# A small first load, key weights in two loads, and context rounded by halves in a one-layer perceiver kernel

### Which function is being tuned?

```python
def reference(x, ctx_1024, ...):           # x: 8 x 64 x 256, ctx_1024: 8 x 1601 x 256, fp32
    # cross attention, 16 heads of 16: queries from the normed x, keys and values from the context
    x = x + _L0_xattn_ref(_layernorm(x, axis=-1), ctx_1024, ctx_1024, Wq, bq, Wk, bk, Wv, bv, Wo, bo)
    # a global latent attention and a local grouped one over the 64 rows, each with its rms norm
    x = x + _L0_attn_ref(_layernorm(x, axis=-1), norm1_w, norm2_w, ...)
    # router over 8 experts, the top one weighs
    x = x + _L0_ffn_ref(_layernorm(x, axis=-1), router_w, router_b, expert_w, expert_b)
    return x

def _L0_xattn_ref(q, k, v, Wq, bq, Wk, bk, Wv, bv, Wo, bo):
    qh, kh, vh = _split_heads(q @ Wq + bq), _split_heads(k @ Wk + bk), _split_heads(v @ Wv + bv)
    attn = softmax(einsum('bhsd,bhtd->bhst', qh, kh) / sqrt(16))
    return merge(einsum('bhst,bhtd->bhsd', attn, vh)) @ Wo + bo
```

### What was edited?

A new input `opening` holds x (64 rows), a 64x64 identity and one epsilon column, 82 KB. It is loaded first, in place of the first 399 columns of the table (128 rows, 199.5 KB). The rest of these columns but x (identity, head mask, epsilons, query and key biases, 143 columns, 71.5 KB) is loaded behind the key weights; the table's x goes with the late constants. The key weights are laid out by output half and loaded in two loads of 128 KB, each with its own semaphore; VectorE rounds and splits half 0, then forms the context's remainder, then does half 1. ScalarE rounds each context part in two activations, one for each feature half, with a semaphore each. Sixteen warming matmuls become thirteen, and three behind the turn of x become two.

```diff
-            sp.dma_start(const[:, 0:C_FIRST], io["table"][:, 0:C_FIRST]).then_inc(first_loaded, 16)
+            sp.dma_start(opening[:], io["opening"]).then_inc(first_loaded, 16)
             load_context(0)
-            sp.dma_start(wk[:].rearrange("p c n -> p (c n)"), io["wk"]).then_inc(wk_loaded, 16)
+            for c in range(DC):
+                sp.dma_start(wk[:, c].rearrange("p e n -> p (e n)"), io["wk"][:, c * D:(c + 1) * D]).then_inc(wk_loaded[c], 16)
+            sp.dma_start(const[:, 0:C_SMALL], io["table"][:, 0:C_SMALL]).then_inc(small_loaded, 16)
             sp.dma_start(wq[:].rearrange("p c n -> p (c n)"), io["wq"]).then_inc(wq_loaded, 16)
             load_context(1)
...
-            sp.dma_start(const[:, C_FIRST:C_END], io["table"][:, C_FIRST:C_END]).then_inc(const_loaded, 16)
+            sp.dma_start(const[:, C_SMALL:C_END], io["table"][:, C_SMALL:C_END]).then_inc(const_loaded, 16)
...
             def split_lo(n, e):
                 c = cols(n, real=True)
-                pool.wait_ge(hi_ready, n + 1)
+                pool.wait_ge((hi0_ready, hi1_ready)[e], n + 1)
...
-            pool.wait_ge(first_loaded, 16)
-            pool.tensor_copy(ident_r[:], ident).then_inc(identr_ready, 1)
             split_lo(0, 0)
             split_lo(1, 0)
+            pool.wait_ge(small_loaded, 16)
+            pool.tensor_copy(ident_r[:], ident).then_inc(identr_ready, 1)
...
-            keep_clock(16, what=warm)
+            keep_clock(13, what=warm)
...
             def project_k(c, n):
                 i = DC * n + c
-                pe.wait_ge(hi_ready, n + 1)
-                if i == 0:
-                    pe.wait_ge(whi_ready, 1)
+                if n == 0:
+                    pe.wait_ge(whi_ready, c + 1)
...
-                    if j == 1 and i == 0:
-                        pe.wait_ge(wlo_ready, 1)
+                    if j == 1 and n == 0:
+                        pe.wait_ge(wlo_ready, c + 1)
                     for e in range(DC):
+                        if j == 0:
+                            pe.wait_ge((hi0_ready, hi1_ready)[e], n + 1)
...
                     turn_x()
-                    keep_clock(3, what=warm)
+                    keep_clock(2, what=warm)
...
             def split_hi(n):
                 c = cols(n, real=True)
                 act.wait_ge(ctx_loaded[n], 16)
-                act.activation(ctx_hi[:, :, c], raw_part(n)[1], ACT.Copy).then_inc(hi_ready, 1)
+                for e, ready in enumerate((hi0_ready, hi1_ready)):
+                    act.activation(ctx_hi[:, e, c], raw_part(n)[1][:, e], ACT.Copy).then_inc(ready, 1)
...
             def keep_k_hi(c, n):
+                if n == 0:
+                    act.wait_ge(small_loaded, 16)
                 act.wait_ge(k_full, DC * n + c + 1)
...
-            dve.wait_ge(wk_loaded, 16)
-            dve.tensor_copy(w_hi[:, :, 0:D], wk[:]).then_inc(whi_ready, 1)
+            def split_wk(c):
+                at = slice(c * P, (c + 1) * P)
+                dve.wait_ge(wk_loaded[c], 16)
+                dve.tensor_copy(w_hi[:, :, at], wk[:, c]).then_inc(whi_ready, 1)
+                dve.wait_ge(whi_ready, c + 1)
+                dve.tensor_tensor(w_lo[:, :, at], wk[:, c], w_hi[:, :, at].bitcast(F32),
+                                  ALU.subtract).then_inc(wlo_ready, 1)
+
             dve.wait_ge(xt_full, 1)
             dve.tensor_copy(xn_t[:].rearrange("p c q -> p (c q)"), xt_ps[:, 0:DC * NQ]).then_inc(xt_ready, 1)
-            dve.wait_ge(whi_ready, 1)
-            dve.tensor_tensor(w_lo[:, :, 0:D], wk[:], w_hi[:, :, 0:D].bitcast(F32),
-                              ALU.subtract).then_inc(wlo_ready, 1)
+            split_wk(0)
...
             split_lo(0)
+            split_wk(1)
+            dve.wait_ge(small_loaded, 16)
```

More of the change, by code:

```diff
@@ L51 @@
 C_BK = C_BQ + DC
-C_X = C_BK + DC
-C_FIRST = C_X + D
-C_ROPE = C_FIRST
+C_SMALL = C_BK + DC
+C_X = C_SMALL
+C_ROPE = C_X + D
 C_RANK = C_ROPE + 4 * DH
@@ L140, in perceiver @@
         ident = const[:, C_IDENT:C_HEAD]
-        x_in, bo_row = const[:, C_X:C_FIRST], const[:, C_BO:C_END]
+        opening = sb("opening", [NQ, D + NQ + 1])
+        x_first, ident_first, eps_first = opening[:, 0:D], opening[:, D:D + NQ], opening[:, D + NQ:D + NQ + 1]
+        x_in, bo_row = const[:, C_X:C_ROPE], const[:, C_BO:C_END]
         x_bo = sb("x_bo", [P, D])
@@ L147, in perceiver @@
         wq = sb("wq", [P, DC, D])
-        wk, wv = (sb(n, [P, DC, D]) for n in ("wk", "wv"))
+        wk, wv = sb("wk", [P, DC, DC, P]), sb("wv", [P, DC, D])
         w_hi, w_lo = (sb(n, [P, DC, 2 * D], F32R) for n in ("w_hi", "w_lo"))
         wo_pad = sb("wo_pad", [P, 4, DM])
-        bq_col, bk_col, bv_col = const[:, C_BQ:C_BK], const[:, C_BK:C_X], const[:, C_BV:C_NORM]
+        bq_col, bk_col, bv_col = const[:, C_BQ:C_BK], const[:, C_BK:C_SMALL], const[:, C_BV:C_NORM]
         raw = sb("raw", [P, DC * T])
@@ L222, in perceiver @@
         xt_ps, q_ps = bank[4], bank[5]
-        first_loaded, const_loaded, wq_loaded, wk_loaded, wv_loaded = (
-            sem(n) for n in ("first_loaded", "const_loaded", "wq_loaded", "wk_loaded", "wv_loaded"))
+        first_loaded, small_loaded, const_loaded, wq_loaded, wv_loaded = (
+            sem(n) for n in ("first_loaded", "small_loaded", "const_loaded", "wq_loaded", "wv_loaded"))
+        wk_loaded = [sem(f"wk_loaded{c}") for c in range(DC)]
         ctx_loaded = [sem(f"ctx_loaded{n}") for n in range(NCH)]
@@ L236, in perceiver @@
         vhi_ready, vlo_ready = sem("vhi_ready"), sem("vlo_ready")
-        hi_ready, lo0_ready, lo1_ready = sem("hi_ready"), sem("lo0_ready"), sem("lo1_ready")
+        hi0_ready, hi1_ready, lo0_ready, lo1_ready = (
+            sem(n) for n in ("hi0_ready", "hi1_ready", "lo0_ready", "lo1_ready"))
         k_full, khi_ready, klo_ready = sem("k_full"), sem("khi_ready"), sem("klo_ready")
@@ L433, in turn_x @@
                 for c in range(DC):
-                    ins = pe.transpose(xt_ps[:, c * NQ:(c + 1) * NQ], xn[:, c * P:(c + 1) * P], ident[0:NQ, 0:NQ])
+                    ins = pe.transpose(xt_ps[:, c * NQ:(c + 1) * NQ], xn[:, c * P:(c + 1) * P], ident_first)
                 ins.then_inc(xt_full, 1)
@@ L809, in split_hi @@
                 act.wait_ge(ctx_loaded[n], 16)
-                act.activation(ctx_hi[:, :, c], raw_part(n)[1], ACT.Copy).then_inc(hi_ready, 1)
+                for e, ready in enumerate((hi0_ready, hi1_ready)):
+                    act.activation(ctx_hi[:, e, c], raw_part(n)[1][:, e], ACT.Copy).then_inc(ready, 1)
             act.wait_ge(first_loaded, 16)
             act.wait_ge(mv_ready, 1)
-            inv_sqrt(x_scale[:], x_log[:], mv[0:NQ, 0, 1:2], x_scaled, 1.0, eps(0, NQ))
+            inv_sqrt(x_scale[:], x_log[:], mv[0:NQ, 0, 1:2], x_scaled, 1.0, eps_first)
             split_hi(0)
@@ L948, in _ @@
             dve.wait_ge(first_loaded, 16)
-            layer_stats(x_in[0:NQ], 0, NQ)
+            layer_stats(x_first, 0, NQ)
             dve.wait_ge(x_scaled, 1)
             dve.wait_ge(mv_ready, 1)
-            dve.tensor_scalar(xn[:], x_in[0:NQ], mv[0:NQ, 0, 0:1], x_scale[:], ALU.subtract, ALU.mult).then_inc(xn_ready, 1)
-            dve.wait_ge(wk_loaded, 16)
-            dve.tensor_copy(w_hi[:, :, 0:D], wk[:]).then_inc(whi_ready, 1)
+            dve.tensor_scalar(xn[:], x_first, mv[0:NQ, 0, 0:1], x_scale[:], ALU.subtract, ALU.mult).then_inc(xn_ready, 1)
+            def split_wk(c):
[5 more added lines that the diff above has]
+                                  ALU.subtract).then_inc(wlo_ready, 1)
             dve.wait_ge(xt_full, 1)
             dve.tensor_copy(xn_t[:].rearrange("p c q -> p (c q)"), xt_ps[:, 0:DC * NQ]).then_inc(xt_ready, 1)
-            dve.wait_ge(whi_ready, 1)
-            dve.tensor_tensor(w_lo[:, :, 0:D], wk[:], w_hi[:, :, 0:D].bitcast(F32),
-                              ALU.subtract).then_inc(wlo_ready, 1)
+            split_wk(0)
             def split_lo(n):
                 c = cols(n, real=True)
-                dve.wait_ge(hi_ready, n + 1)
+                dve.wait_ge(hi1_ready, n + 1)
                 dve.tensor_tensor(ctx_lo[:, 1, c], raw_part(n)[1][:, 1], ctx_hi[:, 1, c].bitcast(F32),
@@ L1157, in rows_first, with by_outputs @@
         return np.transpose(np.reshape(w, (-1, P, w.shape[1])), (1, 0, 2)).reshape(P, -1)
+    def by_outputs(w):
+        return np.transpose(np.reshape(w, (DC, P, DC, P)), (1, 2, 0, 3)).reshape(P, -1)
     shapes = shape_constants()
@@ L1162 @@
     shared = {
-        "wq": rows_first(of("L0_xattn_Wq")), "wk": rows_first(of("L0_xattn_Wk")), "wv": rows_first(of("L0_xattn_Wv")),
+        "wq": rows_first(of("L0_xattn_Wq")), "wk": by_outputs(of("L0_xattn_Wk")), "wv": rows_first(of("L0_xattn_Wv")),
         "wo": rows_first(by_groups(of("L0_xattn_Wo"))),
@@ L1166 @@
             shapes[:, 0:C_BQ], columns(of("L0_xattn_bq")), columns(of("L0_xattn_bk")), np.zeros((P, D), np.float32),
-            shapes[:, C_FIRST:], bv,
+            shapes[:, C_ROPE:], bv,
```

(6 more changed lines are left out.)

### What does the profiler show before the change?

How to read it: one execution, slowest core, us unless ns; L and a number is a source line. 1 busy time by engine, 2 the same in 40 slices (tenths; PEclk the granted TensorE clock), 3 DMA queues, 4 the chain that set the end, 5 groups by cost and what they waited for, 6 DMA issues and landing times.

```text
span 89.8 us, 2565 instructions; the slowest of 8 cores (89.1 to 89.8 us)
## 1 busy us (share of the span) xinstructions
PE 81.4 (91%) x1095; PEld 59.5 (66%) x1095; DVE 41.4 (46%) x95; ACT 41.3 (46%) x92; POOL 37.3 (42%) x61
## 2 busy tenths in 40 slices
PE   5998969899999999899999999999968897989970
PEld 1334837679797898787758888889744575435630
DVE  0216379976497595045465134007261135115940
ACT  5120564902542657986444764650267226424100
POOL 3130079599940003999899999200004000005000
PEclk9999999999999999999999999999999999999999
DMA  1969999999930000000000000000000000000001
GB/s 26 259 182 256 299 259 333 339 338 327 294 124 15 0 0 0 7 0 7 4 7 4 0 7 4 7 0 0 7 0 0 0 0 7 0 0 0 0 7 29
DMA packets 2988, 7.07 MB, mean 79 GB/s; under 512 B 280, under 2 KB 1568, under 8 KB 2848
## 3 DMA queue, kind: packets, MB, share of 16 engines
q1 hardware_dynamic: 2976, 6.90, 25.8%
HBM read 6.83 MB, written 0.07 MB: 77 GB/s over the span
## 4 chain that ended last, share of the span: by engine, by line
PE 65%; ACT 10%; DVE 10%; DMA 6%; issue 3%; POOL 1%; SPq 1%; DVEq 0%; ACTq 0%
PE banks L526 12%; PE banks L462 9%; PE banks L551 8%; PE banks L476 7%; DMA wk<-wk_dram 6%; DVE maxima L984 5%; PE banks L490 4%; PE banks L775 4%; PE banks L536 3%; PE banks L667 3%; PE banks L576 2%; PE banks L684 2%; PE banks L424 2%; PE banks L735 1%; PE banks L502 1%
## 5 line engine op out<-in xcount | busy, mean ns | idle before, releaser
L984 DVE TENSOR_REDUCE maxima<-banks 128x2 f32<-128x896 f32 (+2 forms) x16 | 15.3, 988 | 8.6 <-PE banks L490 8.6
L872 ACT ACTIVATE probs<-banks 128x1024 f32<-128x1024 f32 (+1 forms) x14 | 13.5, 963 | 7.6 <-PE banks L536 7.6
L825 ACT ACTIVATE k_hi<-banks,const 128x448 fp32r<-128x448 f32 (+2 forms) x8 | 4.8, 596 | 10.6 <-PE banks L462 10.6
L324 POOL TENSOR_TENSOR ctx_lo<-raw,ctx_hi 128x448 fp32r<-128x448 f32 (+2 forms) x6 | 6.0, 1021 | 8.4 <-ACT ctx_hi L810 8.4
L551 PE MATMUL banks<-probs,v 128*17 128x64 f32 (+1 forms) x416 | 8.3, 220 | 0.3 <-ACT probs L872 0.3
L424 PE MATMUL banks<-warm 128*128 128x512 bf16 x19 | 6.9, 535 | 1.0 <-DVE warm L947 1.0
L476 PE MATMUL banks<-w_hi,ctx_hi 128*128 128x256 f32 (+1 forms) x26 | 7.8, 300 | 0.0
L551 PEld LDWEIGHTS banks<-probs,v 128*17 128x17 f32 (+1 forms) x416 | 6.1, 97 | 2.2 <-issue 1.3
L476 PE MATMUL banks<-w_lo,ctx_hi 128*128 128x256 f32 (+1 forms) x26 | 7.4, 283 | 0.0
L476 PE MATMUL banks<-w_hi,ctx_lo 128*128 128x256 f32 (+1 forms) x26 | 7.2, 278 | 0.0
L971 DVE SCALAR_TENSOR_TENSOR k_lo<-banks,const,k_hi 128x448 fp32r<-128x448 f32 (+2 forms) x8 | 5.1, 632 | 4.2 <-ACT k_hi L825 4.2
(11 more groups left out here) (191 smaller groups left out, 175.1 us busy)
## 6 DMA issues: line engine op xcount, KB each, us to landing
ew<-expert_w_dram SPq DMA_DIRECT2D x1, 2048.0 KB, 15.9
raw<-ctx_t_dram SPq DMA_DIRECT2D x2, 448.0 KB, 8.6
wo_pad<-wo_dram SPq DMA_DIRECT2D x1, 512.0 KB, 12.5
raw<-ctx_t_dram SPq DMA_DIRECT2D x1, 449.0 KB, 10.9
lqkv<-l_wqkv_dram SPq DMA_DIRECT2D x1, 384.0 KB, 12.2
raw<-ctx_t_dram SPq DMA_DIRECT2D x1, 256.0 KB, 3.3
wk<-wk_dram SPq DMA_DIRECT2D x1, 256.0 KB, 5.8
wq<-wq_dram SPq DMA_DIRECT2D x1, 256.0 KB, 6.3
```

Of the source, the lines that this page charges most:

```text
L324: pool.tensor_tensor(ctx_lo[:, e, c], raw_part(n)[1][:, e], ctx_hi[:, e, c].bitcast(F32), ALU.subtract).then_inc((lo0_ready, lo1_ready)[e], 1)
L825: act.activation(k_hi[:, c, cols(n)], k_bank[(DC * n + c) % 2][:, 0:width(n)], ACT.Identity, bias=bk_col[:, c:c + 1]).then_inc(khi_ready, 1)
L872: act.activation(probs[s % PR][0:r, :, 0:n].rearrange("p h t i q -> p h t (i q)"), s_bank[0:r, s % SC * 2:s % SC * 2 + 2, 0:n * HALF * NQ] ...
L984: dve.tensor_reduce(maxima[:, c, 2 * f:2 * f + 2, n], max_banks(c, n, f)[:, :, 0:width(n, real=True)], AX.X, ALU.max).then_inc(m_taken, 1)
```

### What were the times without the change?

| | before |
|---|---|
| median of 3 runs | 91.59 us (91.51 to 91.99) |
| the profiled execution's own time | 91.57 us |
| its span | 89.8 us |
| TensorE matmul busy | 81.4 us (91%) |
| VectorE, ScalarE, GpSimd busy | 41.4, 41.3, 37.3 us |
| chain that ended last: TensorE, ScalarE, VectorE, DMA | 65%, 10%, 10%, 6% |
| granted TensorE clock, mean of the eight cores | 0.992 to 1.0 |
| DMA share and rate in 2 to 3, 4 to 5, 6 to 7 us | 0.73, 251 GB/s; 0.78, 86 GB/s; 1.04, 319 GB/s |

### Did it help?

Slower: a run takes 0.58% more time than it did.

The changed kernel takes 92.20 us (median of 20 executions) against 91.60 for the kernel before: ratio 1.0058 (95% interval 1.0041 to 1.0075), slower by 0.6%. Ratios here leave disturbed executions out, while medians and the shares of cores with a fallen clock count every execution, so a ratio can lie off the quotient of two medians.

The account below looks back on a forecast made before the run. The prediction took the opening chain of waits, stopped by the second context part's landing, as the bound: 0.42 - 0.15, about 0.3 us gained, a little more from a 0.15 us sooner landing, giving 91.25 us, between 90.5 and 92.0.

Parts of the forecast that it names:

- the second context part lands where it did: Opening loads: 44 KB less ahead but two more transfers to issue, so its landing was left at 10.47 us.
- The prediction's own way to slower: Opening loads: two more issues of 0.43 us delay the second context part by 0.86 us, giving 92.2 us; slower: chance 0.15.
- a lower clock is the lesser danger: TensorE: lower clock from thinner warming, held less likely since the granted clock was 1.00 throughout, also idle at 11 to 12 us.
- The sum of 0.3 us: Opening stage: 0.42 us from sooner rounding less 0.15 us for two activations, about 0.3 us gained.
- The 0.42: ScalarE's rounding of the second context part, from 10.89 us, could start at most 0.42 us sooner, after the landing at 10.47.
- The halves, booked as a cost of 0.15 us: ScalarE's rounding of a context part: two activations cost about 0.15 us more than one.
- the gain passes to the end: Behind the opening stage TensorE is nearly full, so the gain of about 0.3 us should reach the kernel's end.
- making room: Opening warming: three warming matmuls less make room for the first key projection ending about 1 us sooner.

Follow-up runs that it names:

- the repaired change: Changed kernel with query weights issued behind the first half of the key weights, plus three warming matmuls ahead of the second context part's keys: 91.11 us, ratio 0.9957.

### Why was the prediction wrong?

The main cause of the measured outcome (92.20 us, slower by 0.6%, where 91.25 was forecast) is a fallen TensorE clock. The change puts two more issues ahead of the query weights while it starts the first key projection sooner. TensorE then idles between the two, on some cores for 1.0 to 1.5 us. In nearly every execution some of the eight cores are afterwards granted 1.2 GHz instead of 2.4 for some microseconds, and the slowest core sets the time: in 28 of 30 executions of the changed kernel the slowest core was one with a fallen clock. On one chip 30 of 80 core executions of the changed kernel fell, with spans of 90.1 us (median) against 89.05 for those at full clock. Three dummy matmuls in the idle time, with the loads untouched, brought it to 4 of 80 and the time from 92.07 to 91.74 us; on another chip the same kernel had 2 of 80 and 91.54 us, against 91.57 for the kernel before. With the query weights' load issued two places sooner and the dummy matmuls in the wait that was left, it was 0 of 80 and 91.11 us, against 91.58 for the kernel before.

The clock is not all of the miss. With the dummy matmuls and the loads left as they are the changed kernel only comes back to the time of the kernel before, and in the executions of these runs with no fallen core the medians are 91.49 and 91.68 us. So of the 0.95 us between forecast and result roughly 0.5 to 0.7 us go with the clock, and 0.3 to 0.5 us are a gain that did not come (an estimate from 92.20, 91.54 and 91.74 us, taken across chips).

Point by point:

- **That the second context part lands where it did: failed.** The prediction held fewer bytes ahead of this load against two more transfers and took their difference for nothing (44 KB in its text; the sizes of the loads give 48). The landings moved with the time of issue: SyncE issued this part at 3.86 us instead of 2.57, and over the eight cores it landed at a median of 10.60 us instead of 9.66, the query weights at 9.07 instead of 7.99. Over six profiles of kernels with these loads in this order the medians are 10.2 to 10.7 us and 8.5 to 9.1. With the two added loads issued by ScalarE this part came at 9.82 us and the query weights at 7.83, with the same bytes. Of the 1.29 us by which the issue moved, about 0.95 are the two added issues; the rest is that the first two issues take 0.57 us each instead of 0.38 and 0.42. The prediction's own way to slower, that the two added issues delay this part, had a delay of 0.86 us, the right size, and a time of 92.2 us, but that its time was met is luck: it had 0.44 us arrive through a later rounding at full clock. Measured, the rounding started 0.23 us later and the score maxima behind it 0.11 us later (medians).
- **That a lower clock is the lesser danger: failed, and this is the step that decided the sign.** The argument was that the kernel before idles from 11 to 12 us at a granted clock of 1.00. It did, but ahead of that it kept TensorE going from the warming through both key projections and the queries, with no gap over 0.25 us. The change took that cover away. I had not asked what TensorE does between a first key projection that ends sooner and a query projection whose load comes later.
- **The sum of 0.3 us, 0.42 for a sooner rounding less 0.15 for doing it by halves: its near agreement on one core is luck.** On the core that was slowest before, the score maxima start 0.35 us sooner, of which 0.19 are the sooner start of the rounding and 0.16 the shorter way from there. The 0.42 was too large: it was read from the chain of waits, which counts the rounding from 10.89 us; on the timeline it starts at 10.78, and 0.31 us was to be had. The halves, booked as a cost of 0.15 us, gained as much: from the start of the rounding to the first score maxima it is 4.32 to 4.36 us on the eight cores before and 4.19 to 4.21 on the seven that kept their clock in that stage. The two activations do take more than one, 1.05 us against 0.95, but the remainders start and end sooner for it. That core was also the one whose context part landed last before the change; over the eight cores the maxima start 0.11 us later.
- **That the gain passes to the end: it did not in this kernel.** Its slowest cores at full clock stand at 89.75 us in the result's executions and at 89.45 on another chip, where the kernel before has 89.7 to 89.9; with the dummy matmuls they stand at 89.70 and 89.90. The 89.45 flatters it, since the cores with the latest loads are those that drop out of this count. Two kernels with no fallen clocks are faster: 91.20 us for the kernel before with only the shorter warming (91.57 with the long one, ratio 0.9967), and 91.11 us for the repaired change (ratio 0.9957 on another chip). Their intervals overlap, so nothing here shows that the new loads and the halves gain anything beyond the shorter warming, which the prediction had only as making room.

First I held the wait ahead of the query projection alone to be the cause. With the query weights' load issued two places sooner and no dummy matmuls, 20 of 80 core executions still had the lower clock. The one of them that a profile shows had waited 0.96 us for the query weights and fell 0.4 us into a wait of 1.29 us for the second context part, so this run does not part the two waits. What is shown is wider: the falls come with idle time in this stage and go when it is filled. From 7 to 10.5 us, before any core fell, TensorE was busy for 3.27 to 3.50 us on the cores of the kernel before, for 1.99 to 2.50 on the four fallen cores in two profiles of the changed kernel, for 2.48 to 3.45 on eleven of its twelve others, and for 3.29 to 3.50 in the kernel that never fell. It is no sharp rule: the twelfth had 2.14 us and kept its clock, one core with dummy matmuls had 2.75 and fell, and the kernel before with shorter warming, with 2.67 to 3.11 us, had no fall in 80. Which idle time counts, and why a core falls in one execution and not in the next, stays open. The Trainium skill, "TensorE: Matmul & The Clock Gate", section "What's actually happening", says that the gate between the two rates follows how busy the engine has been lately; the traces agree (0.84 us of work in the 2 us from 8 to 10, granted clock 0.50 from 12 to 14 us on the same core).

### What carries over to other kernels?

A load that is split or added pushes back the issue of every load behind it, here by 0.47 us each for loads of 128 and 71.5 KB, and fewer bytes ahead did not make up for it: two such loads and slower first issues made the next two land 0.5 to 1.1 us later. When a change lets TensorE start something sooner, look at what it waits for next, on all cores and not on one: idle time that costs nothing on the path may cost the clock, and with eight cores one fallen core in an execution is enough. What worked here was both at once: the load that comes next in TensorE's order ahead of all that is needed later, and a few dummy matmuls in the wait that remains. The sooner load alone left 20 of 80 core executions fallen. Measure the smallest part of a change alone first: here the shorter warming by itself gave 0.37 us.

### What did the runs show that I had not expected?

A lower clock met some cores of nearly every execution: 48 of 160 core executions, in 19 of 20 executions, with a mean clock near 0.98 and about 1.0 us more span each (90.20 against 89.20 us, medians). The single profile of before, with no such core, gave no hint of it. The changed kernel with the long warming had a time 2.0 us above its largest span on two chips (nine executions in all), where the others have 1.77 to 1.80 us; the spans don't show where this lies.
